# Query matmuls placed between the two exchanges of the sums, and one-hot matrices stored in layer 0 and loaded in layer 1

## The edit

TensorE's round issues the first quarter of the next batch's queries between `sums_row` and `sums_col`, instead of behind both. In layer 0 the SyncE queue stores each batch's `OH` to a new table in DRAM, `window_dram`, once both halves are made, and VectorE refills the buffer only when that store has landed. In layer 1 VectorE no longer makes `OH`; the SyncE queue loads it from the table once the batch before has been summed, and TensorE waits for that load.

```diff
--- before.py
+++ after.py
@@ -47,6 +47,7 @@
     kv_table = nc.dram_tensor("kv_table", (NP, 2 * D), F32, kind="Internal").ap()
     rel_dram = nc.dram_tensor("rel_dram", (G, J * P), BF16, kind="Internal").ap()
     block_dram = nc.dram_tensor("block_dram", (G, J), I32, kind="Internal").ap()
+    window_dram = nc.dram_tensor("window_dram", (G, P, J * P), F32, kind="Internal").ap()
     gate_dram = nc.dram_tensor("gate_dram", (G, ROW), F32, kind="Internal").ap()
     edge_gates = nc.dram_tensor("edge_gates", (J, 4, CH), U8, kind="Internal").ap()
 
@@ -166,7 +167,7 @@
 
         S = {n: sem(n) for n in """x_loaded x2_loaded dst_loaded dste_loaded gates_in first_weights weights_loaded
             rel_stored block_loaded gate_stored edges_stored edges_loaded
-            rel_loaded gate_loaded out_stored""".split()}
+            rel_loaded gate_loaded windows_stored windows_loaded out_stored""".split()}
         counts = """consts_made rel_made gate_made prep_step kv_copied kv_free gates_made loops_step seen_step
             pool_go sp_go stat_step moment_step var_ready sd_ready rs_ready
             xn_ready tp_ready ht_ready proj_ready q_made x_kept
@@ -313,6 +314,18 @@
                     sp.sem_inc(S["sp_go"], 1)
                     sp.dma_start(gates[:, :], gate_dram[ds(n, 1), :]).then_inc(S["gate_loaded"], 16)
 
+                def windows(n):
+
+                    there = window_dram[ds(n, 1), :, :].rearrange("a p n -> (a p) n")
+                    if l == 0:
+                        sp.wait_ge(*done("oh_ready", n * 2 + 2))
+                        sp.sem_inc(S["sp_go"], 1)
+                        sp.dma_start(there, OH[:, :]).then_inc(S["windows_stored"], 16)
+                    else:
+                        sp.wait_ge(*done("agg_ready", n * 4 + 4 * G))
+                        sp.sem_inc(S["sp_go"], 1)
+                        sp.dma_start(OH[:, :], there).then_inc(S["windows_loaded"], 16)
+
                 def features(n, hh):
                     sp.wait_ge(*done("e_ready", n * 4 + (2 * hh - 2)))
                     sp.sem_inc(S["sp_go"], 1)
@@ -326,6 +339,7 @@
                 if l:
                     features(0, 0)
                     features(0, 1)
+                    sp.wait_ge(S["windows_stored"], 16 * G)
                 pipelined(sp, (store, 2), (stored, 0), slots=4)
                 places(1)
                 def round(n, c, i=0):
@@ -339,6 +353,8 @@
                         features(n + 1, 1)
                     if c + 2 < G:
                         places(n + 2)
+                    if c:
+                        windows(n - 1)
 
                 round(0, 0)
                 with sp.Fori(0, 7) as i:
@@ -346,6 +362,7 @@
                         round(i * 3 + (1 + k), 1 + k, i)
                 for n in range(22, G):
                     round(n, n)
+                windows(G - 1)
 
             full = N // P
             for b0, b1 in ((0, DVE_OUT // 2), (DVE_OUT, (DVE_OUT + full) // 2), (DVE_OUT // 2, DVE_OUT), ((DVE_OUT + full) // 2, full)):
@@ -705,8 +722,10 @@
                     te.matmul(gain_at_d, hsel[:, :], RCD[:, :], start=True, stop=True).then_inc(S["rce_ready"], 1)
 
                 def add_up(n, c, q):
-                    if q == 0:
-                        pe.wait_ge(*done("oh_ready", n * 2 + (2 * G * l + 2)))
+                    if q == 0 and l == 0:
+                        pe.wait_ge(*done("oh_ready", n * 2 + 2))
+                    if q == 0 and l:
+                        pe.wait_ge(S["windows_loaded"], n * 16 + 16)
                     pe.wait_ge(*done("pv_ready", n * 4 + (4 * G * l + q + 1)))
                     pe.wait_ge(*done("act_col", n * (2 * J) + (2 * T * l + 8 * (q - 1))))
                     for m in range(4):
@@ -738,10 +757,10 @@
                         edge_part(n, 3)
                     if soft:
                         sums_row(n - 1)
-                        sums_col(n - 1)
                     if more:
                         queries_of(n + 1, 0)
                     if soft:
+                        sums_col(n - 1)
                         turn_alpha(n - 1)
                         spread_gains(n - 1)
                     if more:
@@ -1019,9 +1038,11 @@
                     dve.wait_ge(*done("rce_ready", n + G * l))
                     v.tensor_scalar(RCD[:, :], dsel[:, :], cols[:, 3:4], None, ALU.mult).then_inc(S["rcd_done"], 1)
 
-                def windows(n, hh):
+                def windows(n, c, hh):
                     if hh == 0:
-                        dve.wait_ge(*done("agg_ready", n * 4 + 4 * G * l))
+                        dve.wait_ge(*done("agg_ready", n * 4))
+                    if hh == 0 and c:
+                        dve.wait_ge(S["windows_stored"], n * 16)
                     v.tensor_tensor(OH[:, hh * 8 * P:(hh + 1) * 8 * P].rearrange("p (m n) -> p m n", m=8),
                                     iota_row[:, :].unsqueeze(1).broadcast_to([P, 8, P]),
                                     rel_edge[:, ds(n * J + 8 * hh, 8)].unsqueeze(2).broadcast_to([P, 8, P]),
@@ -1074,10 +1095,13 @@
                     if logits:
                         add_edges(n, c, i, 3)
                         products(n, c, 3)
-                    if soft:
-                        windows(n - 1, 0)
+                    if soft and l == 0:
+                        windows(n - 1, c - 1, 0)
+                    if soft:
                         carry_sum(n - 1)
-                        windows(n - 1, 1)
+                    if soft and l == 0:
+                        windows(n - 1, c - 1, 1)
+                    if soft:
                         sum_before(n - 1)
                         gains(n - 1)
                     if logits:
```

## What the kernel has to compute

```python
q = (x @ Wq + bq).reshape(n, H, C)          # H = 8 heads, C = 16
k = (x @ Wk + bk).reshape(n, H, C)
v = (x @ Wv + bv).reshape(n, H, C)
e = (edge_attr @ We).reshape(-1, H, C)
k_j = k[src] + e
v_j = v[src] + e
logits = jnp.sum(q[dst] * k_j, axis=-1) / np.sqrt(C)
m = jax.ops.segment_max(logits, dst, num_segments=n)
ex = jnp.exp(logits - m[dst])
denom = jax.ops.segment_sum(ex, dst, num_segments=n)
alpha = ex / denom[dst]
agg = jax.ops.segment_sum(alpha[..., None] * v_j, dst, num_segments=n)
```

## The kernel as it stood

| | us |
|---|---|
| median of 3 runs | 2028.09 |
| lowest and highest | 2023.45 to 2036.91 |
| the profiled execution's own time | 2020.4 |
| its span in the profile | 2018.7 |

### One profiled run, no edit

The page is one execution under the profiler, slowest core; times in us unless marked ns, Lnnn a source line. Parts: engine busy times, 40 slices in busy tenths (PEclk is TensorE's granted clock), DMA queues, the critical chain, the costliest instruction groups (busy, mean ns, idle before and its releaser), DMA issues.

```text
span 2018.7 us, 34439 instructions
## 1 busy us (share of the span) xinstructions
PE 1294.0 (64%) x8024; PEld 1092.7 (54%) x8025; DVE 1196.0 (59%) x2701; ACT 857.8 (42%) x2586; POOL 959.8 (48%) x1012
## 2 busy tenths in 40 slices
PE   3716656656665666689916675757676676767592
PEld 1415556545555556568316564746565564656382
DVE  5407665656556656744415676666667676677646
ACT  1404554545454545534402534343443545344442
POOL 1363665565556656120170555554545545555062
PEclk9857777777877777769956777778687777878696
DMA  6332323332323333100241333332333333332001
GB/s 140 113 91 74 98 88 90 94 98 81 100 89 102 86 92 100 48 0 0 73 120 58 95 98 102 93 104 87 107 89 100 97 97 100 97 106 59 0 0 32
DMA packets 78615, 166.50 MB, mean 82 GB/s; under 512 B 26149, under 2 KB 41042, under 8 KB 78373
## 3 DMA queue, kind: packets, MB, share of 16 engines
q0 software_dynamic: 39936, 109.11, 18.9%
q1 hardware_dynamic: 36127, 54.38, 8.9%
q10 hardware_dynamic: 2438, 1.89, 0.3%
HBM read 156.56 MB, written 8.75 MB: 82 GB/s over the span
## 4 chain that ended last, share of the span: by engine, by line
PE 34%; DVE 27%; another core or an unknown queue 20%; issue 14%; DMA 1%; POOL 1%; DVEq 1%; ACT 1%; SPq 0%; ACTq 0%; POOLq 0%
PE PS L661 7%; PE PS L662 6%; DVE KV L935 4%; DVE PR L942 3%; DVE OH L1025 3%; PE PS L714 3%; DVE Ls L949 3%; PE PS L797 3%; PE PS L672 3%; PE PS L788 2%; PE PS L640 2%; DVE KV L1040 2%; PE PS L696 1%; POOL KV L419 1%
## 5 line engine op out<-in xcount | busy, mean ns | idle before, releaser
L419 POOL DMA_INDIRECT KV<-kv_table,idx x832 | 878.9, 1056 | 785.2 <-PE PS L714 345.1
L661 PE MATMUL PS<-QT,OHT 128*128 x1664 | 419.2, 342 | 115.9 <-issue 54.5
L661 PEld LDWEIGHTS PS<-QT,OHT 128*128 128x128 f32 x1664 | 329.2, 246 | 127.6 <-issue 124.2
L662 PE MATMUL PS<-QT,OHT 128*128 x1664 | 392.9, 325 | 5.7 <-issue 5.7
L549 ACT ACTIVATE AGG<-AGG,PC,RCS x832 | 320.8, 386 | 46.2 <-issue 37.0
L662 PEld LDWEIGHTS PS<-QT,OHT 128*128 128x128 f32 x1664 | 325.2, 242 | 5.3 <-issue 5.1
L714 PE MATMUL PS<-OH,KV 128*128 128x128 f32 x1664 | 247.2, 296 | 18.0 <-DVE KV L1040 8.5
L541 ACT ACTIVATE PC<-PS 128x4 f32<-128x4 f32 x208 | 36.1, 174 | 508.0 <-PE PS L714 354.2
L714 PEld LDWEIGHTS PS<-OH,KV 128*128 128x128 f32 x1664 | 222.4, 208 | 27.9 <-issue 25.3
L545 ACT ACTIVATE AGG<-PS 128x127 f32 x832 | 219.1, 263 | 43.2 <-issue 39.1
L935 DVE TENSOR_TENSOR KV<-KV,PS 128x1024 f32<-128x1024 f32 x104 | 125.7, 1209 | 187.9 <-remote 148.3
(11 more groups left out here) (164 smaller groups left out, 1593.3 us busy)
## 6 DMA issues: line engine op xcount, KB each, us to landing
REL<-rel_dram SPq DMA_DIRECT2D x52, 512.0 KB
KV<-kv_table,idx POOLq DMA_INDIRECT x832
EA<-in_edge_batch SPq DMA_DIRECT2D x52, 256.0 KB
kv_table<-KV SPq DMA_DIRECT2D x52, 128.0 KB, 1.7
X<-in_x SPq DMA_DIRECT2D x2, 832.0 KB, 10.7
GATES<-edge_gates SPq DMA_DIRECT2D x8, 208.0 KB, 8.4
out<-Y SPq DMA_DIRECT2D x2, 448.0 KB
idx<-in_src_batch SPq DMA_DIRECT2D x52, 8.0 KB, 1.6
```

The source lines that it names most:

```text
L419: g.indirect_dma_start(KV[:, s, j, :], None, kv_table, bass.IndirectOffsetOnAxis(ap=idx[:, s, j:j + 1], axis=0)).then_inc(gathered[s][hh], 16)
L661: te.matmul(o, OHT[:, q // 2, 0, e0:e0 + P], QT[:, ds(blk, P)], start=True, stop=False)
L662: last = te.matmul(o, OHT[:, q // 2, 1, e0:e0 + P], QT[:, ds(blk + P, P)], start=False, stop=True)
```

## A guess before measuring

The prediction took each round as a chain between VectorE and TensorE, neither full. From 2028 us it took 39 (layer 1) and 10 (layer 0), and added 12 for contention: 1991 us, 8 in 10 between 1950 and 2035.

## Measured

Change in run time: +0.94%.

The changed kernel takes 2047.66 us (median of 31 runs, 2030.23 to 2070.11) against 2027.01 us for the kernel before on the same chips (31 runs): a ratio of 1.0094, 95% interval [1.0073, 1.0116]. It is 0.9% slower, where 1991 us was forecast. In a later session on one chip the ratio was 1.0134 [1.0079, 1.0188].

A forecast was written before the change was run, and what follows sets the result against it.

The forecast's parts named there:

- the gains come near 1330.5 instead of 1331.4: Layer 1, row of sums to gains: gains 0.9 us sooner; 1.5 us taken in each of 26 rounds, 39 us.
- Alpha was to be ready 2.4 us behind the column: Layer 1: alpha and the gains no longer queue behind queries, so alpha is ready 2.4 us after the column.
- 1.1 foreseen: Layer 1: with a VectorE one-hot half of 1.22 us gone, the column's input is ready about 1.1 us earlier.
- 0.5 foreseen: Layer 1: with the queries ahead of it, the column of sums runs 0.5 us later than before.
- 10 us were forecast: Layer 0, one-hots kept: 0.4 us a round gained, 10 us in all, bounded by 1.50 us idle behind the gains.
- Contention: Added 26 stores and 26 loads, 54.5 MB: hidden but for contention, estimated to cost 12 us in all.
- The way that was named for a slower end: Transfers delay gathers or other loads 2 us a round while queries push the column back: about 2060 us; over 1% slower: 0.16.

## Review

### Why the prediction was wrong

The measured cause: the new order of TensorE loses more in layer 1 than all the rest brings. With the stores and loads kept and the old order back in both layers the kernel took 0.987 of the time before; with the new order in layer 1 alone it took 1.028; with the new order in layer 0 alone 0.982. The change as made took 1.009.

**The step that failed: "the gains come near 1330.5 instead of 1331.4", taken as 1.5 us in each of 26 rounds, 39 us in layer 1.** In a round TensorE turns the sums into a row, then into a column; VectorE makes alpha and the gains of the column; TensorE turns these, and queries and edge matmuls of the next batch follow until it turns the logits. The step followed the way to the gains and put what comes behind them at nothing. Its own working gave 0.9 us; 1.5 was taken. Measured, over 20 rounds, the way from the row to the gains stayed as it was (9.33 us before, 9.29 after), and the round became 1.6 us longer. Two things were wrong.

*The queries were treated as a load to be moved out of the way; they also brought TensorE's clock up.* Before, eight query matmuls ran between the column of sums and the turn of alpha, while VectorE made alpha. After, TensorE stands idle there, 2.84 us in the round shown and 3.5 us on average, and in the stretch behind, from the gains to the next turn of the logits, the mean granted clock is 0.62 instead of 0.90; this means that far more of it runs at the lower of the two levels (1.2 against 2.4 GHz). That stretch of queries and edge matmuls grew from 4.53 to 6.53 us, and the one behind it, up to the column of the maxima, by 0.95 us; 1.3 us came back between that column and the row of sums. The run that shows what the idle gap does: in the kernel before with nothing changed but the order (0.995; gap 2.5 us on average), eight matmuls that nobody reads, put into the gap, brought the clock of the stretch from 0.58 to 0.97, the stretch from 6.92 to 4.30 us and the kernel to 0.969, while the way from the row to the gains stayed at 8.10 us. Adding work to TensorE removed 2.7% of the time. The page "TensorE: Matmul & The Clock Gate" of the Trainium skill, in Part 1 on the clock gate, says that the clock follows how busy TensorE has recently been, between these two levels; the traces agree, with 0.90 behind the gap that the queries filled and 0.62 behind the idle one.

*Alpha was to be ready 2.4 us behind the column; it took 3.5 us from the end of the column's matmul (2.35 before).* This ate what the step had right. The queries were out of alpha's way, which brought 1.6 us, and VectorE was ready for the column 0.7 us sooner (1.1 foreseen). But VectorE went on 1.53 us after the column's matmul had ended by the profile, where it was 0.42 us before, and the column itself started 0.2 us later (0.5 foreseen). With the loads but the old order the way from the row to the gains fell to 8.39 us, with the new order but VectorE's one-hots still made to 8.10 us. Each half of the change brings about 1 us there; together they bring none. Freed of the one-hots, VectorE is ready about 1 us before the column starts behind the queries, and then goes on late: in all 65.4 us of waiting in layer 1. Putting the one-hot work back as dead work on VectorE (55 us of it) took that wait away (0.2 us) and cost nothing: 1.006, against 1.013 for the changed kernel on the same chip.

**What held, and how far.** Layer 0: 10 us were forecast, and its profile shortened from 684.1 to 672.3 us, stores included. That this fits is in part luck. The clock behind the gap fell in layer 0 too (0.80 to 0.52, the stretch from 3.0 to 3.9 us), which the forecast left out and other stretches outweighed; and six profiles with the same code in layer 0 (the changed kernel twice, and four kernels that differ from it in layer 1 alone) have it at 672 to 696 us. Contention: 12 us were taken, and no run shows the term by itself. With the transfers and the old order layer 0 took 696.3 us, 12.2 us more than in the profile before, but on a chip where the kernel before took 2045.85 us and not 2027.01. TensorE waited 5.5 us for loads, four waits in all. The way that was named for a slower end, transfers that delay other loads while the queries push the column back, is not what happened: with the transfers and the old order the kernel was faster (0.987), with the loads cut to a sixteenth, so that most of layer 1's one-hot matrices are stale, it was no faster than the changed kernel (1.024), and the column started 0.2 us later.

**The sum.** By the profiles layer 1 lost 32.5 us where 39 us of gain were forecast, layer 0 shortened by 11.8 us with its stores, and the rest of the kernel by some 4 us: 16.3 us longer in all, against 37 us shorter by the forecast. Layer 1 alone is off by 71.5 us, more than the 56.7 us between 1991 and 2047.66 us.

**Not settled.** Why TensorE's columns are seen so late. In layer 1 of the changed kernel VectorE goes on up to 3.3 us after the end of the column's matmul by the profile; where this was over 1 us the column had followed the queries without a pause, but not every such column was late. It is part of what ate the filling in the changed kernel: there the clock rose as well, to 0.82, and the stretch behind the gains fell by 1.5 us, but the way from the row to the gains grew by 0.65 us and that from the column of the maxima to the row by 1.4 us, and the kernel stayed at 1.005. So the clock's price is shown in the kernel with the new order alone; in the changed kernel, giving it back did not give the time back. Also open is why the same code of layer 1 took 818.2 us in the changed kernel and 852.3 us with the old order in layer 0; most of the difference, 31 us, is VectorE waiting for the two columns.

### What to carry to other kernels

Before moving matmuls out of a place where TensorE would otherwise wait, look at the granted clock of the stretch behind that place, and cost the stretch at the lower clock: with the new order alone a gap of 2.5 us was followed by a stretch 2.4 us longer than before, on the average of 20 rounds. Two savings that each shorten the same exchange between two engines need not add (here 1 us each, and none together); follow the exchange with both in place and see who then waits. Where a gap can't be avoided, matmuls that nobody reads can be cheaper than idling, which is worth one run; it gained 2.7% here in one kernel and nothing sure in another.

### What the runs showed of the hardware that was not expected

Eight extra matmuls a round on the engine that is the busiest made the whole kernel 2.7% faster (0.995 to 0.969). And a small matmul's result can be seen late: the column's matmul runs 0.4 to 0.6 us, yet VectorE, with nothing else to do, went on up to 3.3 us after its end in layer 1 of the changed kernel. In that of the kernel with the new order alone it was 1.3 us at the most, and mostly 0.6 us or less. The trace of the kernel before had it already, at the column of the maxima, which follows other matmuls without a pause:

```profile
1307.90 0.38 PE L686 MATMUL PS<-ones,before 1*128 1x1 f32 x2
...
1311.80 0.16 DVE L972 COPY cols<-PS 128x1 f32<-128x1 f32 x1 [3.96 <-remote]
```

Over 20 rounds of layer 1 VectorE went on 2.8 us after that matmul's end on average, and 0.42 us after that of the column of sums, ahead of which TensorE had stood idle (3.4 us a round). The change put the column of sums behind a run of matmuls as well, and its result then came 1.5 us after the end; that could have been read beforehand. No run here shows what TensorE or the semaphore does in that time.
